# A graph network's five unweighted stages: all 49 node tiles swept densely with two float32r products a block

### What is the reference?

```python
def _sage_conv(h, src, dst, Wl, bl, Wr):                 # stages 0 and 1
    agg = segment_sum(h[src], dst, N) / max(deg, 1)[:, None]
    return agg @ Wl.T + bl + h @ Wr.T
def gcn_conv(x, src, dst, W, b):                         # stage 2 (W is 128 x 64) and stages 3, 4
    h = x @ W                                            # self-loops added to src and dst
    return segment_sum(h[src] * (dinv[src] * dinv[dst])[:, None], dst, N) + b
def _L3(h):                                              # stages 5 to 13
    for l in range(3):
        out, x = h @ W[l, 0], h
        for k in range(1, 4):
            x = segment_sum(w[:, None] * x[src], dst, N)
            out = out + x @ W[l, k]
        h = relu(layernorm(h + out + bias[l]) * gamma[l] + beta[l])
    return h
x = layernorm(x + _L0(x)); x = layernorm(x + _L1(x))
x = layernorm(x + _L2(x)); x = layernorm(x + _L3(x))
```

### What does the change do?

In stages 0 to 4 all 49 tiles are dense (13 column groups instead of 11 and 8 tiles by edges). The features are split into two parts, `x_high` (the upper 12 bits of the mantissa) and `x_low` (the rest), written as float32r; the narrow stage 2 holds both parts side by side in one tile of 128 columns and needs one product. The count blocks are still read as bfloat16, into four buffers `raw`, and are copied on chip to float32r (`converted`, four buffers), some units by VectorE and the others by ScalarE; TensorE multiplies the converted ones. No rows are gathered in these stages and no rows table is written for stages 1 to 4. The counts come from four lists of 143, 353, 286 and 91 columns instead of three of 215, 285 and 225; the 567 columns of weights are all placed from stage 1 on, one for each unit that TensorE has used. The work after a column group is spread over fixed numbers of units behind it (`TURN`, `MIXED`, `HIDE`). The weighted stages' arithmetic is unchanged.

```diff
-FIRST = Split([4, 4], [4] * 9 + [3, 2], 108, -6)
-EARLY = Split([4, 4], [4] * 9 + [3, 2], 12, 8)
+WHOLE = Split([], [4] * 11 + [3, 2])
 LATE = Split([4, 4, 4, 4], [4] * 7 + [3, 2], 9, -2, last=2)
-SPLITS = [FIRST, SECOND] + [EARLY] * 3 + [LATE] * 9
-CUTS = [0, 3, 7, len(EARLY.dense)]
+SPLITS = [WHOLE] * STAGES + [LATE] * (STG - STAGES)
+CUTS = [0, 2, 7, 11, len(WHOLE.dense)]
...
-         for i, (chunk0, chunk1) in enumerate(((132, 347), (334, 619), (607, CHUNKS)))]
+LISTS = [Lanes(chunk0, chunk1, 4 * CUTS[i] * P, min(4 * CUTS[i + 1] * P, N))
+         for i, (chunk0, chunk1) in enumerate(((0, 143), (130, 483), (469, 755), (741, CHUNKS)))]
...
+def by_vector(a, k, u):
+    if a == 2:
+        return u % 2 == 1
+    if k == PASSED - 1:
+        return False
+    return u in ((9, 11) if k == 0 else (1, 3, 5, 7))
...
+            def converts(n):                                    # ScalarE; VectorE has the same with tensor_copy
+                act.wait_ge(raw_in[n % RAW], (n // RAW + 1) * 16)
+                if n >= CONVERTED:
+                    act.wait_ge(unit_used, n - CONVERTED + 1)
+                cols = unit_columns(n)
+                act.activation(converted[n % CONVERTED][:, 0:cols], raw[n % RAW][:, 0:cols], ACT.Copy).then_inc(scalar_converted, 1)
...
+                for o in range(nb):                             # TensorE, swept(n)
+                    for i, part in enumerate(parts_of(a)):
+                        last = u == PASSED - 1 and o == nb - 1 and i == len(parts_of(a)) - 1
+                        ins = pe.matmul(bank[:, 0:w * P], part[:, first + o, :], converted[n % CONVERTED][:, o * w * P:(o + 1) * w * P],
+                                        start=u == 0 and o == 0 and i == 0, stop=last and not own)
...
+            def split_up(high, low, x):                         # VectorE
+                rest = rest_of[:, 0:x.shape[1], 0:x.shape[2]]
+                then(V.tensor_single_scalar(rest.bitcast(I32), x.bitcast(I32), -4096, ALU.bitwise_and))
+                V.tensor_copy(high, rest)
+                return V.tensor_tensor(low, x, rest, ALU.subtract)
...
+                for i in range(LISTS[NC].lane):                 # GpSimd
+                    pool.wait_ge(unit_used, UNIT0[1] + i)
+                    scatter(NC, i)
+                for a in range(STAGES, STG):
+                    p, rows_from = SPLITS[a], tables[a % 2]
+                    pool.wait_ge(rows_out, (GROUP0[a] - GROUP0[STAGES - 1]) * 16)
```

More of the change, by code:

```diff
@@ L8 @@
 BF16 = mybir.dt.bfloat16
+F32R = mybir.dt.float32r
 ALU = mybir.AluOpType
@@ L167, with ending @@
 AHEAD_UNITS = 6
+CONVERTED = 4
+RAW = 4
+PASSED = len(WHOLE.dense)
+def by_vector(a, k, u):
[4 more added lines that the diff above has]
+    return u in ((9, 11) if k == 0 else (1, 3, 5, 7))
+BY_VECTOR = [by_vector(a, k, u) for a in range(STAGES) for k in range(PASSED) for u in range(PASSED)]
+VECTOR_BY = [0] + list(itertools.accumulate(BY_VECTOR))
+SCALAR_BY = [n - v for n, v in enumerate(VECTOR_BY)]
+SUMS, TURN, MIXED, HIDE = 1, 3, 5, 5
+def ending(n):
+    return [divmod(n, PASSED * PASSED)[0:1] + (n // PASSED % PASSED,)] if 0 <= n < UNIT0[STAGES] and n % PASSED == PASSED - 1 else []
 def pace(a, c):
@@ L178, in turning @@
 def turning(beat):
-    return [(a, r) for a in range(STG) if 0 <= beat - BEAT0[a] < 2 * SPLITS[a].beats
+    return [(a, r) for a in range(STAGES, STG) if 0 <= beat - BEAT0[a] < 2 * SPLITS[a].beats
             for r in range(SPLITS[a].ng) if BEAT0[a] + SPLITS[a].turns[r] == beat]
@@ L407, in program @@
         unit_in = [sem(f"unit_in{i}") for i in range(SLOTS)]
+        raw_in = [sem(f"raw_in{i}") for i in range(RAW)]
+        vector_converted, scalar_converted = names("vector_converted scalar_converted")
         (unit_used, row_high_in, row_parts_in, batch_done, x_rdy, rows_out, z_done, f_zt_ps, f_zt_done, f_h_ps, f_h_done,
@@ L477, in parts_of, with wait_converted, unit_columns @@
         def parts_of(a):
[L479 to L489, removed]
+            return [x_high] if a == 2 else [x_high, x_low]
+        def wait_converted(eng, n):
+            if BY_VECTOR[n]:
+                eng.wait_ge(vector_converted, VECTOR_BY[n + 1])
+            else:
+                eng.wait_ge(scalar_converted, SCALAR_BY[n + 1])
+        def unit_columns(n):
+            k, u = divmod(n % (PASSED * PASSED), PASSED)
+            return WHOLE.dense[k] * WHOLE.dense[u] * P
         def tiles_v(a):
@@ L769, in fast @@
                 wait_zeroed(act, zeroed_weights, 1, LATE.zeros)
-                for a, p in enumerate(SPLITS):
+                for n in range(1 - CONVERTED, UNIT0[STAGES] + 2 * PASSED):
+                    if n + CONVERTED - 1 < UNIT0[STAGES] and not BY_VECTOR[n + CONVERTED - 1]:
+                        converts(n + CONVERTED - 1)
+                    for a, r in ending(n - 11):
+                        if a == 1:
+                            norm_turned_out(a, r)
+                    for a, r in ending(n - 10):
+                        if a == 2:
+                            rooted(a, r)
+                    for a, r in ending(n - 8):
+                        if a == 1:
+                            rooted(a, r)
+                        if a == 4:
+                            moved_out(a, r)
+                    for a, r in ending(n - HIDE - 1):
+                        if a == 2:
+                            hidden_out(a, r)
+                        if a == 4:
+                            rooted(a, r)
+                    for a, r in ending(n - TURN - 1):
+                        if turns_back(KINDS[a]):
+                            turned_out(a, r)
+                    for a, r in ending(n - SUMS):
+                        sums_out(a, r)
+                for a in range(STAGES, STG):
+                    p = SPLITS[a]
                     for b in range(-SOON, p.turns[-1] + 2):
@@ L1088, in fast, with swept, settled @@
                     batches(BEAT0[STG] + b)
+            def swept(n):
+                a, k, u = n // (PASSED * PASSED), n // PASSED % PASSED, n % PASSED
+                w, first, nb = WHOLE.dense[k], WHOLE.order[u][2], WHOLE.order[u][3]
+                at = DENSE_AT[a, k]
+                bank, own = dense_bank[at % 2], KINDS[a] in (2, 3, 4)
+                if u == 0 and at >= 2:
+                    pe.wait_ge(z_done, at - 1)
+                if k == 0 and a:
+                    pe.wait_ge(x_rdy, GROUP0[a - 1] + u + 1)
+                wait_converted(pe, n)
+                for o in range(nb):
[3 more added lines that the diff above has]
+                                        start=u == 0 and o == 0 and i == 0, stop=last and not own)
+                if u == PASSED - 1 and own:
+                    ins = selves(a, bank, WHOLE.starts[k], w)
+                ins.then_inc(unit_used, 1)
+            def settled(n):
+                for a, r in ending(n - 12):
+                    if a == 1:
+                        narrowed(r)
+                for a, r in ending(n - 10):
+                    if a == 1:
+                        normed(r)
+                for a, r in ending(n - HIDE - 2):
+                    if a == 2:
+                        mixed(a, r)
+                for a, r in ending(n - MIXED):
+                    if a in (0, 1):
+                        mixed(a, r)
+                    if a == 2:
+                        hidden(a, r)
+                for a, r in ending(n - TURN):
+                    if turns_back(KINDS[a]):
+                        turned(a, r)
+                    else:
+                        mixed(a, r)
             def batches(beat):
-                for a, p in enumerate(SPLITS):
+                for a in range(STAGES, STG):
+                    p = SPLITS[a]
                     for batch in range(p.batches):
@@ L1104, in narrowed @@
                 pe.wait_ge(norm_turned, r + 1)
-                for j in range(SECOND.order[r][3]):
+                for j in range(WHOLE.order[r][3]):
                     ins = pe.matmul(t_bank[0][:, j * D1:(j + 1) * D1], zT4[(GROUP0[1] + r) % 2][:, j, :], wc[:, :],
@@ L1187, in edges @@
                     ins = pe.matmul(bank[:, low:low + WIN], rows_[:, at_, :], windows[:, at_, :], start=begins and k == 0,
-                                    stop=ends and not own and k == 2, skip_group_check=True)
-                if ends and own:
-                    ins = selves(a, bank, first, w, True)
+                                    stop=ends and k == 2, skip_group_check=True)
                 if n == HB - 1:
@@ L1209, in turned @@
                             continue
[L1210 to L1212 removed]
+                        for k, part in enumerate(parts_of(a)):
+                            ins = pe.matmul(t_bank[1][:, j * P:(j + 1) * P], part[:, first + j, :], ident_r[:, :],
+                                            start=k == 0, stop=k == 1)
                 ins.then_inc(f_zt_ps, 1)
@@ L1692, in fast @@
                 dve.wait_ge(in_x, 32)
```

(50 more changed lines are left out.)

276 lines of the change are left out of this document (109 added, 167 removed).

### What does the profiler show before the change?

The page is one execution under the profiler, slowest core; times in us unless marked ns, Lnnn a source line. Parts: engine busy times, 40 slices in busy tenths (PEclk is TensorE's granted clock), DMA queues, the critical chain, the costliest instruction groups (busy, mean ns, idle before and its releaser), DMA issues.

```text
span 6740.6 us, 83924 instructions
## 1 busy us (share of the span) xinstructions
PE 5489.1 (81%) x29669; PEld 2922.1 (43%) x29670; DVE 3536.9 (52%) x9923; ACT 1309.6 (19%) x3688; POOL 4647.8 (69%) x4671
## 2 busy tenths in 40 slices
PE   0010560979888999989999999999999999999998
PEld 0010230544544454445544545455454455545444
DVE  8970800534454343435555475554646655455576
ACT  0000000101111000113233232332322323233222
POOL 4787777777756777777577575766757657577664
PEclk9999785999999999999999999999999999999999
DMA  9776340656677666778889898888988888889876
GB/s 363 286 305 243 89 142 2 196 169 186 187 230 221 205 204 212 229 254 315 300 309 320 305 322 300 294 307 310 322 304 311 308 295 308 303 320 309 319 285 220
DMA packets 657251, 1754.15 MB, mean 260 GB/s; under 512 B 131674, under 2 KB 406675, under 8 KB 554392
## 3 DMA queue, kind: packets, MB, share of 16 engines
q1 hardware_dynamic: 401066, 1408.82, 59.6%
q0 software_dynamic: 148368, 218.90, 10.8%
q10 hardware_dynamic: 107388, 120.98, 5.2%
HBM read 1513.28 MB, written 236.26 MB: 260 GB/s over the span
## 4 chain that ended last, share of the span: by engine, by line
PE 53%; POOL 19%; DVE 12%; issue 9%; DMA 5%; ACT 2%; ACTq 0%; POOLq 0%; SPq 0%; DVEq 0%
PE pwide L1157 37%; POOL counts L652 11%; PE pwide L1153 9%; POOL ring_f L695 4%; DMA ring_f<-table,f_src 4%; POOL weights L652 4%; PE pstep L1187 3%; PE pwide L1246 1%; DVE hot L1734 1%; DVE ring_f L1729 1%; DVE room L1348 1%; DVE lane_val L1353 1%; DVE ring_f L1733 1%; DVE stats L1853 1%; DVE zz L1756 1%
## 5 line engine op out<-in xcount | busy, mean ns | idle before, releaser
L695 POOL DMA_INDIRECT ring_f<-table,f_src x3168 | 3097.3, 978 | 1509.7 <-issue 786.6
L1157 PE MATMUL pwide<-room,acc 128*128 128x512 f32 (+2 forms) x4410 | 1887.7, 572 | 27.5 <-DMA room<-weights 27.5
L1157 PE MATMUL pwide<-room,hcur 128*128 128x512 f32 (+2 forms) x3528 | 1499.9, 569 | 0.0
L1729 DVE SCALAR_TENSOR_TENSOR ring_f<-ring_f,f_wgt 128x128 f32<-128x128 f32 x2592 | 759.1, 347 | 1104.4 <-ACT ring_f L796 1100.4
L796 ACT ACTIVATE ring_f<-ring_f,f_wgt 128x128 bf16<-128x128 f32 x2592 | 884.1, 393 | 1748.8 <-DMA ring_f<-table,f_src 952.5
L1157 PEld LDWEIGHTS pwide<-room,acc 128*128 128x128 f32 x4410 | 807.0, 193 | 713.3 <-issue 652.3
L652 POOL DMA_INDIRECT counts<-lane_val,lane_idx x725 | 812.8, 1121 | 326.0 <-issue 249.0
L1153 PE MATMUL pwide<-room,hcur 128*128 128x512 bf16 (+2 forms) x2695 | 819.9, 372 | 239.1 <-DMA room<-counts 239.1
L1153 PE MATMUL pwide<-room 128*128 128x512 bf16 (+2 forms) x2695 | 999.9, 372 | 0.0
L1157 PEld LDWEIGHTS pwide<-room,hcur 128*128 128x128 f32 x3528 | 640.8, 191 | 538.6 <-issue 489.6
L1187 PEld LDWEIGHTS pstep<-hot,ring_f 128*128 128x128 bf16 x6624 | 405.3, 99 | 684.4 <-issue 345.0
(11 more groups left out here) (340 smaller groups left out, 3342.6 us busy)
## 6 DMA issues: line engine op xcount, KB each, us to landing
room<-weights SPq DMA_DIRECT2D x693, 1024.0 KB
room<-counts SPq DMA_DIRECT2D x495, 512.0 KB
room<-weights SPq DMA_DIRECT2D x162, 768.0 KB
weights<-zz SPq DMA_DIRECT2D x63, 1792.0 KB
room<-weights SPq DMA_DIRECT2D x162, 512.0 KB
counts<-zz ACTq DMA_DIRECT2D x44, 1568.0 KB, 8.5
ring_f<-table,f_src POOLq DMA_INDIRECT x3168
room<-counts SPq DMA_DIRECT2D x100, 384.0 KB
```

What stands on the lines that cost most here:

```text
L695: pool.indirect_dma_start(out=ring_f[:, slot, :], out_offset=None, in_=rows_from[:, :], in_offset=bass.IndirectOffsetOnAxis(ap=f_src[:, c: ...
L1157: ins = pe.matmul(bank[:, 0:w * P], x_of(a)[:, first + o, :], room[:, n % SLOTS, o * w * P:(o + 1) * w * P], start=begins, stop=ends)
L1729: ins = V.scalar_tensor_tensor(rows_[:, i, :], rows_[:, i, :], f_wgt[:, batch * HB + i:batch * HB + i + 1], high[:, i, :], ALU.mult, ALU.s ...
```

### How long did it take before?

| | us or share |
|---|---|
| time, median of 3 runs | 6738.48 (6735.4 to 6740.74) |
| profiled execution: its time, its span | 6742.86, 6740.6 |
| TensorE products (PE) busy | 5489.1 (81%) |
| GpSimd (POOL) busy | 4647.8 (69%) |
| VectorE (DVE), ScalarE (ACT) busy | 3536.9 (52%), 1309.6 (19%) |
| DMA, mean over the span | 260 GB/s |
| granted TensorE clock, mean | 0.958 of full speed |

### What happened to the run time?

Run time went down by 3.1%.

The changed kernel takes 6532.81 us (median; 6509.55 to 6540.24) against 6739.61 us: ratio 0.9688, 95% interval 0.9662 to 0.9713. The profiled execution took 6509.55 us, span 6507.7 us. The forecast was 6310 us, so about half of the expected gain is missing.

A forecast was written before the change was run, and what follows sets the result against it. GpSimd's scatters bound stage 0 (stage 1 63 us later); conversions and count reads set stages 1 to 4 at 1090 us, from 1587. Weighted stages begin 434 us earlier: 6738 - 434, about 6305; predicted 6310 us, range 6210 to 6470.

The forecast's parts named there:

- The direction: Whole kernel: faster than before, chance 0.87; within 0.2%, 0.02; slower, 0.11.
- a float32r product streams at about a bfloat16 product's pace: Stages 1 to 4: 512 columns stream in 0.216 us, as in bfloat16.
- not at a float32 one's: Rival, stages 1 to 4: 0.461 us a product, 1936 us, kernel about 7150 us; chance of slower 0.11.
- stage 0 is paced by GpSimd's scatters at 1.50 us a column: Stage 0: 148 more columns at 1.50 us each put the last one at about 1393 us.
- nothing changes behind the first weighted product: Weighted stages to the end: kernel stays as it is, so their start's shift, 434 us, is the whole effect.
- 280 us each: Full stages 1, 3 and 4: 280 us taken for each.
- 259 us for the sweep: Full stage on TensorE: 600 block products, twice, at bfloat16 pace take 259 us.
- ScalarE's term: Full stage: ScalarE converts two thirds of a sweep in at most 281 us.
- the scaling from another cast: ScalarE's conversions: time scaled from its cast of 384 columns in 521 ns.
- put at 250 us, by reading the counts at 320 GB/s: Narrow stage 2: reading 79 MB of counts takes 246 us and bounds it; 250 taken.
- not 1420: End of stage 0: stage 1 begins near 1420 us, 63 us later than before the change.

The follow-up runs named there:

- the other repairs: Changed kernel with longer first list, ten narrow-stage raw buffers, split layer norm there, stage 4 conversions reshared, one transpose for two products in stage 1: 6373.01 us.

### Why was the prediction half right?

The change made the kernel 207 us faster (6739.61 to 6532.81 us); 430 had been forecast. The main cause of the gain is the float32r products. With all 49 tiles swept but three bfloat16 products a block (two in the narrow stage 2) the kernel took 6833.7 us, 95 more than before the change, and stages 1 to 4 took 1548 us; with two float32r products (one in the narrow stage) it takes 6532.8 us and they take 1244. Counted up to the first weighted product, stages 1 to 4 fell from 1587 us to 1249 (1469.8 to 2719.0 us in the profile). Stage 0 ended 112 us later: GpSimd has 873 columns of counts to place instead of 725, and waits for VectorE on the way.

What held. The direction; that a float32r product streams at about a bfloat16 product's pace and not at a float32 one's (0.2276 us against 0.216 and 0.461 for 512 columns); that stage 0 is paced by GpSimd's scatters at 1.50 us a column (1.51 where the wait for VectorE was taken out); that nothing changes behind the first weighted product (3789 us in the profiled execution against 3796).

What failed, in order of size:

1. The full stages (1, 3 and 4) were put at 280 us each, the larger of two terms: 259 us for the sweep (one pass over all blocks of the counts) and at most 281 for ScalarE's conversions. They took 327, 302 and 314 us, 102 us more together. The step that failed is that TensorE's time was taken as the sweep alone: its other products were put at nothing. A sweep runs at 0.2276 us a product, 22.3 us for a group of four tiles, which makes it 273 us and not 259; the products for finished groups (self-loops, weights, transposes) stand in the same queue and add 1.7 us a group in stage 3 and 3.9 in stage 1, some 21 and 48 us over the 12.25 groups of a stage. Products of this kind had been there before the change and were seen in its profile. With the self-loop products left out stage 3 fell by 7 us, each of its middle groups by 0.9, and with one transpose for two products stage 1 fell by 4: these products are on the path. Stage 4 lost a further 15 us, 1.5 us a group, to conversions in line behind VectorE's layer norm; with one of VectorE's conversions moved to a later unit, beside repairs of other stages, it took 297 to 299 us. ScalarE's term was mis-sized as well: it was busy for only 206 to 220 us of each full stage. It has 123 of a full stage's 169 units (one read of counts each) to convert, more than the two thirds reckoned with, but takes 1.91 us for 2048 columns where the scaling from another cast gives 2.78. So 280 stood for a bound that does not hold, and that it lay above the sweep of 259 was luck that hid part of the missing term.

2. The narrow stage was put at 250 us, by reading the counts at 320 GB/s. It took 302, with DMA at 259 GB/s, and no engine full. Four raw buffers were not turned over faster: a read took 4.5 us to land, a conversion on ScalarE 1.9. With three buffers the stage took 380 us, with ten 255; with ten and the layer norm split around a conversion 219 to 221, and DMA at 356 GB/s. So the 320 GB/s were no limit either. The bandwidth had been taken as the bound without asking how many reads the buffers keep under way.

3. Stage 1 began at 1470 us, not 1420. GpSimd sat idle for 55 us, 14 before the change, while VectorE prepared more and longer lists, a wait that the forecast had put at nothing; with all of the first list placed ahead of that wait, stage 1 began at 1431 us. The rest lies behind the last scatter: 43 to 44 us passed from there to stage 1 where 27 had been forecast. Some 7 of these 17 are seen in the chain of waits: the last counts land (2.1 us), are read (3.5) and converted (1.5) before the next product can start; the others were not followed up.

The limits lie close together. With the second product left out the full stages fell only to 278 to 296 us, where the feeding holds them. So, by this run, even with less work on TensorE stages 1 and 4 would not have come down to the 280 us forecast (296 each). With three raw buffers instead of four the full stages grew to 340, 340 and 385 us: the turnover of the buffers is a second limit close behind, which the forecast did not have.

The remaining 23 us between the profiled execution (6509.55 us) and the median lie in executions without a trace. In the traces of the variants the part from the first weighted product on, which none of them changes, took 3793 to 3816 us, against 3789 in the profiled execution, so this one came out short by chance.

### What carries over to other kernels?

Price a stage of a pipelined kernel by all that stands in the bounding engine's queue, the work of the stage before it included; the sweep's own products were 93% of a column group's time in stage 3 and 85% in stage 1. Where a stage streams from DRAM through a few buffers, work out the number of buffers over landing plus use beside the bandwidth. Here 169 reads of 6.4 us (4.5 to land, 1.9 to convert) make 270 us with four buffers and 360 with three, and 302 and 380 were measured. With ten the landing itself grew to 5.9 us, so the rule does not carry on to any number. Before taking a part of a change for its gain, undo it alone: here the larger part of the rewrite lost 95 us by itself, and the smaller one paid for it.

### What did the runs show of the hardware?

A float32r product of 512 columns follows the one before it in 0.227 us (74 in 16.79), a bfloat16 one in 0.216 (60 in 12.95), so a pass of float32r is 5% dearer, at the full granted clock (1.00, the 2.4 GHz level). The Trainium skill, "TensorE: Matmul & The Clock Gate" (section "Wait — 56ns, not 53.3ns?"), gives 215.7 ns from start to start for 512 columns at that level; the bfloat16 products here agree with 0.216 us.

A float32r product of 128 columns takes about half as long as one of 512, not a quarter: 8 self-loop products took 0.84 us (0.105 each), and with them left out a column group of stage 3 fell by 0.9 us. A bfloat16 product of 128 columns takes a quarter: 12 took 0.67 us (0.056 each) in the kernel with three bfloat16 products.

ScalarE took 1.91 us and VectorE 1.24 us to turn 2048 columns from bfloat16 to float32r.

A read of 512 KB took 4.5 us from issue to landing in the narrow stage with four buffers, 5.9 us with ten, and 9.5 us with ten and the layer norm split, where the stage moved 356 GB/s.

VectorE's long comparison of two tensors in SBUF halves GpSimd's scatter: 18 or 19 columns in 50 us beside it, 37 beside the same comparison in short instructions with a scalar per partition, in spite of 65 us more of VectorE's time. The Trainium skill, "GPSIMD Engine Reference" (section "1. Specifications"), says that GpSimd shares its SBUF interfaces with VectorE and that instructions of VectorE with two SBUF inputs contend for them; these runs agree, but do not part the second operand from the length of the instruction (2.95 us against 0.27). The size: with the other repairs in place the kernel took 6373.0 us with the comparison of two tensors and 6320.9 with the scalars, 52 us less.
